# Six of 32 drives of a state-space scan made by GpSimd from broadcast rows of B

## The chip, the cores and the metric

The kernel runs on one core of a Trainium2 chip (trn2). The metric is the device time of one execution, in microseconds. A profile is one execution taken by the hardware profiler. Engines are TensorE (PE, its weight loads PEld), VectorE (DVE), ScalarE (ACT), GpSimd (POOL) and SyncE (SP), which here only issues DMAs.

## What is computed

A model of six blocks over x of 4 sequences by 1024 tokens by 128 channels: a gated feed-forward, a selective state-space block, the feed-forward again, a mixture of experts, attention, the mixture again. The change lies in the state-space block, which is a part of the kernel's first stage. Its core, for 256 inner channels and 16 states a channel:

```python
delta = softplus(dt + b_dt)
A = -exp(A_log)
def step(h, inp):
    dlt_t, B_t, C_t, x_t = inp
    dA = exp(dlt_t[:, :, None] * A)
    h = h * dA + dlt_t[:, :, None] * B_t[:, None, :] * x_t[:, :, None]
    y_t = einsum('bdn,bn->bd', h, C_t)
    return h, y_t
```

## The kernel before

The first stage is macaron_phase. The 4096 tokens are cut in 8 chunks of 512 (CHUNKS), two to a sequence. The 256 inner channels lie on 128 partitions in two blocks (NB = 2), and each has 16 states (NS). A tile is one chunk, one block and one state: 128 channels by 512 tokens. A chunk has PER = 32 tiles, the stage 256 (TILES). Tile i belongs to chunk i // 32; its number in the chunk is t = i % 32.

For each tile there are six steps, each on its own engine:

- spread (L1087, TensorE): a matmul with a one-hot column of pick repeats row n of B over 128 partitions, into one of two PSUM banks (BANK_DRIVE + i % 2). Its input bc holds B and C in two parts, so that a fast form of fp32 keeps the precision.
- drive (L871, VectorE): that bank times u = delta * xc, back into the bank.
- decays (L646, ScalarE): exp(delta * A) into one of six buffers, four tiles ahead.
- scan (L884, VectorE): the recurrence along the 512 tokens, state = decay * state + drive, from SBUF (decay) and PSUM (drive), into one of four state buffers. In the odd chunks it starts from carry.
- read_state (L464 and L468, GpSimd): in the even chunks first a copy of the last column into carry, then state times the row of C, into one of four read buffers (they lie in taps_in). GpSimd can't make the drive in place of VectorE as long as B lies in PSUM, as it reads SBUF here throughout.
- accumulate (L1092, TensorE): four transposing matmuls add the product to y in PSUM, two tiles late (LAG).

The row of C comes by DMA. store_c (L383) writes C of a chunk, 16 rows of 512, to c_rows in DRAM, at t = 24 of the chunk before; load_c (L391, from SyncE's queue) reads one row back, repeated over all partitions, 256 KB, into one of four c_all buffers, once the read four tiles earlier is done.

The order on every engine is written out by hand: a loop over i, with the other work of the stage hung on fixed t. Chunk w is scanned while chunk w + 1 (m) is convolved and projected, the first feed-forward of chunk w + 2 (c) is made, and the end of chunk w - 1 (p) is finished. In VectorE's list: t = 1 and 17 gate_z (L893, waits for the last sums of a block), 7 add_x and statistics, 8 and 14 gate_mix (L858), 18 and 23 ffn_add with statistics, 20 bc_low. In TensorE's: the convolution (L1040) at t = 0 to 3 and 6, 7, 9, 10, projections at 4, 5, 11, 15, 16, 18, 20. In GpSimd's: the products that make delta and u at t = 21 to 31 (for chunk 0 also at 2 to 5). Before the loop GpSimd has rest(1) (L426).

The later stages (routing, experts, attention) are left as they are. In the routing stage VectorE's L1467 compares two tensors in SBUF while GpSimd's L1352 multiplies two others.

## Time and profile before

| | us |
|---|---|
| median of 3 runs | 2104.04 |
| lowest, highest | 2101.65, 2104.12 |
| the profiled execution | 2100.87 |
| its span, first to last instruction | 2099.1 |
| VectorE busy in the span | 1355.3 (65%) |
| TensorE busy | 1750.7 (83%) |
| GpSimd busy | 804.3 (38%) |
| ScalarE busy | 1022.4 (49%) |

The page of the profile gives these shares over the whole span, and stages with different limits are mixed in them. The scan loop runs from 61 to 718 us, the routing stage begins at about 754. A row of the timeline gives the start, the time that the instruction took, its engine, line and tiles, and in brackets how long the engine sat idle before it and what ended that.

### The profile page before, as it was taken

To read this page: it belongs to the slowest core of one execution; us is meant where nothing else is said; L and a number is where in the kernel's file an instruction comes from. 1 tells how busy PE (TensorE), PEld (TensorE's weight loads), DVE (VectorE), ACT (ScalarE), POOL (GpSimd) and SP (SyncE) were. 2 spreads that over 40 slices of the span, in tenths; PEclk is the share of its full clock that TensorE was granted. 3 is DMA by queue.
4 is the path that set the end of the run, shared out by engine and by line. 5 is a ranking of instruction groups with operands and counts; after the bars stand their busy time and mean duration, and the time that the engine had idled before them with its cause. 6 is when DMAs were issued, how large, how long until landed. Compare 5 with 4: busy or idle time off the path is not lost. (4 is left out here: it accounts for less than half of the span.)

```text
span 2099.1 us, 38888 instructions
## 1 busy us (share of the span) xinstructions
PE 1750.7 (83%) x11130; PEld 1416.6 (67%) x11131; DVE 1355.3 (65%) x2948; ACT 1022.4 (49%) x2217; POOL 804.3 (38%) x881
## 2 busy tenths in 40 slices
PE   6799989889888736888279999999999999639883
PEld 4555646546554435777168898998898898638772
DVE  3688788888888636333636767767767767573334
ACT  5967676676674413555133433433433433315551
POOL 0675775766657406777110010010001000047773
PEclk9879789799785656999579999999999999759997
DMA  2233333333333230112300000000000000101115
GB/s 77 91 108 105 103 103 105 108 98 114 101 101 119 72 136 25 48 49 48 83 1 1 0 0 0 0 0 0 0 0 0 0 0 0 40 10 49 48 49 136
DMA packets 83024, 111.69 MB, mean 53 GB/s; under 512 B 11546, under 2 KB 44766, under 8 KB 82432
## 3 DMA queue, kind: packets, MB, share of 16 engines
q1 hardware_dynamic: 72864, 91.39, 14.8%
q0 software_dynamic: 9216, 17.85, 3.2%
q10 hardware_dynamic: 864, 1.51, 0.2%
q8 instruction: 35, 0.57, 0.1%
q14 instruction: 45, 0.37, 0.1%
HBM read 95.76 MB, written 15.99 MB: 53 GB/s over the span
## 5 line engine op out<-in xcount | busy, mean ns | idle before, releaser
L1945 ACT ACTIVATE attn_probs<-attn_ps_s,attn_neg_max 128x128 f32<-128x128 f32 (+7 forms) x258 | 190.8, 740 | 368.9 <-DVE attn_neg_max L1983 283.3
L468 POOL TENSOR_TENSOR taps_in<-mac_state,mac_c_all 128x512 f32<-128x512 f32 x256 | 326.2, 1275 | 114.7 <-DVE mac_state L884 114.5
L1868 PE MATMUL attn_ps_o<-attn_v,attn_pT 128*128 x2304 | 303.4, 277 | 2.3 <-issue 1.4
L1868 PEld LDWEIGHTS attn_ps_o<-attn_v,attn_pT 128*128 128x128 f32 x2304 | 277.5, 192 | 7.8 <-issue 5.8
L1842 PE MATMUL attn_ps_s<-attn_xk,attn_y 128*128 (+1 forms) x1158 | 268.0, 358 | 1.1 <-ACT attn_probs L1945 1.1
L1983 DVE TENSOR_REDUCE attn_neg_max<-attn_ps_s 128x1 f32<-128x128 f32 (+7 forms) x258 | 194.2, 753 | 75.0 <-PE attn_ps_s L1844 73.4
L1792 POOL CAST attn_m<-attn_m_all 128x256 fp32r (+1 forms) x33 | 13.2, 401 | 546.6 <-PE attn_ps_p L1812 544.5
L1613 ACT ACTIVATE experts_hT<-experts_ps_h,experts_b 128x128 f32<-128x128 f32 x576 | 164.6, 369 | 104.1 <-PE experts_ps_h L1580 104.1
L646 ACT ACTIVATE mac_decay<-mac_delta,neg_a 128x512 f32<-128x512 f32 x256 | 175.8, 714 | 77.2 <-DVE mac_state L884 75.9
L1842 PEld LDWEIGHTS attn_ps_s<-attn_xk,attn_y 128*128 128x128 f32 x1158 | 195.3, 190 | 26.3 <-issue 1.3
L871 DVE TENSOR_TENSOR mac_bank<-mac_u,mac_bank 128x512 f32<-128x512 f32 x256 | 174.1, 680 | 54.5 <-PE mac_bank L1087 52.0
L1092 PE MATMUL mac_bank<-ident,taps_in 128*128 128x128 f32 x1024 | 201.0, 332 | 4.4 <-POOL taps_in L468 4.4
L2020 DVE COPY attn_pT<-attn_ps_t 128x512 f32<-128x512 f32 (+3 forms) x384 | 198.5, 545 | 2.7
L1087 PE MATMUL mac_bank<-mac_bc,mac_pick 64*128 64x512 f32 x256 | 154.4, 604 | 51.7 <-DVE mac_state L884 49.6
L1092 PEld LDWEIGHTS mac_bank<-ident,taps_in 128*128 128x128 f32 x1024 | 133.5, 165 | 77.1 <-issue 57.9
L884 DVE TENSOR_TENSOR_SCAN mac_state<-mac_decay,mac_carry,mac_bank 128x512 f32<-128x512 f32 x128 | 163.8, 1280 | 12.7 <-issue 1.3
L1552 POOL DMA_INDIRECT expert_rows<-experts_ys,target x144 | 151.6, 1053 | 50.1 <-issue 39.6
L1856 PE MATMUL attn_ps_t<-ident,attn_probs 128*128 128x128 f32 x1152 | 169.9, 275 | 0.0
L1590 PE MATMUL experts_ps_y<-w,experts_hT 128*128 x1152 | 165.1, 286 | 0.9 <-ACT experts_hT L1613 0.9
L1580 PE MATMUL experts_ps_h<-experts_xT,experts_w 128*128 128x128 f32 x1152 | 164.6, 287 | 0.1
L884 DVE TENSOR_TENSOR_SCAN mac_state<-mac_decay,mac_bank 128x512 f32<-128x512 f32 x128 | 156.2, 1221 | 12.2 <-issue 0.9
L1540 POOL DMA_INDIRECT experts_xs<-token_rows,source x144 | 140.8, 978 | 54.2 <-issue 37.5
(251 smaller groups left out, 2888.3 us busy)
## 6 DMA issues: line engine op xcount, KB each, us to landing
mac_c_all<-c_rows SPq DMA_DIRECT2D x256, 256.0 KB, 3.2
combine_rows<-expert_rows SPq DMA_DIRECT2D x32, 256.0 KB, 5.4
w<-in_w SPq DMA_DIRECT2D x2, 2048.0 KB, 10.0
experts_xs<-token_rows,source POOLq DMA_INDIRECT x144, 2.5
expert_rows<-experts_ys,target POOLq DMA_INDIRECT x144, 2.3
x<-in_hidden SPq DMA_DIRECT2D x8, 256.0 KB, 5.4
token_rows<-mac_stage SPq DMA_DIRECT2D x8, 256.0 KB, 3.8
token_rows<-ln_stage SPq DMA_DIRECT2D x8, 256.0 KB, 2.7
```

The costliest lines, as they stand in the source:

```text
L468: pool.tensor_tensor(read[:, i % READS, :], state[:, i % STATES, :], c_all[:, i % CSLOTS, :], ALU.mult)\
L646: act.activation(decay[:, i % DECAYS, :], delta[:, q % 2, blk, :], ACT.Exp, scale=g.neg_a[:, blk, n:n + 1]).then_inc(decay_ready, 1)
L871: dve.tensor_tensor(bank[:, BANK_DRIVE + i % 2, :], u[:, q % 2, blk, :], bank[:, BANK_DRIVE + i % 2, :], ALU.mult).then_inc(driven, 1)
L884: dve.tensor_tensor_scan(state[:, i % STATES, :], decay[:, i % DECAYS, :], bank[:, BANK_DRIVE + i % 2, :], initial, ALU.mult, ALU.add).the ...
L1092: last = pe.matmul(bank[:, BANK_Y, j * P:(j + 1) * P], source[:, j * P:(j + 1) * P], ident[:, :], start=(first and j == 0), stop=final, is ...
L1590: last = pe.matmul(ps_y[:, m, 0:D], hT[:, m, c, :], g.w2[:, bass.ds(e * F + c * D, D)], start=(c == 0), stop=(c == FC - 1))
L1842: pe.matmul(ps_s[:, i % 2, lo:wide], y[:, slot, one, i * P:(i + 1) * P], xk[:, b % 2, two, lo:wide], start=(k == 0), stop=(hi < n and k == 2))
L1856: last = pe.transpose(ps_t[:, u % 2, (j - lo) * P:(j - lo + 1) * P], probs[:, s % 2, j * P:(j + 1) * P], g.ident[:, :])
L1868: last = pe.matmul(ps_o[:, 0:D], pT[:, s % 2, j * P:(j + 1) * P], v[:, G % 2, j, (s // TB) * D:(s // TB + 1) * D], start=(j == 0), stop=(j ...
L1945: act.activation(probs[:, s % 2, 0:n], ps_s[:, s % 2, 0:n], ACT.Exp, bias=neg_max[:, s % 2:s % 2 + 1], accum_out=row_sum[:, s % 4:s % 4 + ...
L1983: dve.tensor_reduce(neg_max[:, s % 2:s % 2 + 1], ps_s[:, s % 2, 0:(s % TB + 1) * P], AX.X, ALU.max, negate=True).then_inc(max_ready, 1)
L2020: dve.tensor_copy(pT[:, s % 2, lo * P:hi * P], ps_t[:, u % 2, 0:(hi - lo) * P])\
```

## The change

In each chunk the tiles 3, 6, 9, 12, 15 and 18 (HAND) get their drive in another way: SyncE loads row n of B, repeated over the partitions, into one of two buffers b_all; GpSimd multiplies it by u into one of two buffers hand_drive, both in SBUF; the scan takes its input from there. These 48 tiles have no spread and no drive on VectorE. The other tiles keep both, and take turns on the two banks by a count of their own (spread_no). The drive by GpSimd of tile i + 1 stands ahead of the read of tile i. Its load is queued when the hand tile before it has its row of C queued, or at t = 0 for the first of a chunk. store_c writes all 32 rows of B and C. Several waits count accordingly.

```diff
+        HAND = (3, 6, 9, 12, 15, 18)
+        HAND_TILES = [i for i in range(TILES) if i % PER in HAND]
+        hand_no = {i: k for k, i in enumerate(HAND_TILES)}
+        spread_no = {i: k for k, i in enumerate(i for i in range(TILES) if i % PER not in HAND)}
+        spread_tile = list(spread_no)
...
+        b_all = s_.sb("b_all", [P, 2, CH])
+        hand_drive = s_.sb("hand_drive", [P, 2, CH])
...
-                sp.dma_start(c_rows[m % 2, :, :], c_own[NS:BC, :]).then_inc(c_stored, 16)
+                sp.dma_start(c_rows[m % 2, :, :], c_own[:, :]).then_inc(c_stored, 16)
...
+            def load_b(i):
+                q, blk, n = where(i)
+                k = hand_no[i]
+                sp.wait_ge(c_stored, 16 * (q + 1))
+                if k >= 2:
+                    sp.wait_ge(hand_driven, k - 1)
+                sp.dma_start(b_all[:, k % 2, :],
+                             c_rows[q % 2, n:n + 1, :].to_broadcast([P, CH])).then_inc(b_in[k % 2], 16)
...
             store_c(0)
+            load_b(HAND_TILES[0])
             for i in range(TILES):
                 load_c(i)
+                if i in hand_no and hand_no[i] + 1 < len(HAND_TILES) and i % PER != HAND[-1]:
+                    load_b(HAND_TILES[hand_no[i] + 1])
                 w, t = divmod(i, PER)
+                if w > 0 and t == 0:
+                    load_b(i + HAND[0])
...
+            def drive_by_hand(i):
+                q, blk, n = where(i)
+                k = hand_no[i]
+                pool.wait_ge(b_in[k % 2], 16 * (k // 2 + 1))
+                pool.wait_ge(u_ready, 2 * q + blk + 1)
+                if k >= 2:
+                    pool.wait_ge(scanned, HAND_TILES[k - 2] + 1)
+                pool.tensor_tensor(hand_drive[:, k % 2, :], u[:, q % 2, blk, :], b_all[:, k % 2, :], ALU.mult)\
+                    .then_inc(hand_driven, 1)
...
             for i in range(TILES):
+                if i + 1 in hand_no:
+                    drive_by_hand(i + 1)
                 read_state(i)
...
             def scan(i):
                 q, blk, n = where(i)
                 dve.wait_ge(decay_ready, i + 1)
-                dve.wait_ge(driven, i + 1)
+                if i in hand_no:
+                    dve.wait_ge(hand_driven, hand_no[i] + 1)
+                    source = hand_drive[:, hand_no[i] % 2, :]
+                else:
+                    dve.wait_ge(driven, spread_no[i] + 1)
+                    source = bank[:, BANK_DRIVE + spread_no[i] % 2, :]
...
-                drive(i)
+                if i not in hand_no:
+                    drive(i)
                 scan(i)
...
-                if i >= 2:
-                    pe.wait_ge(scanned, i - 1)
-                pe.matmul(bank[:, BANK_DRIVE + i % 2, :], pick[:, n:n + 1].to_broadcast([2 * BC, P]),
+                k = spread_no[i]
+                if k >= 2:
+                    pe.wait_ge(scanned, spread_tile[k - 2] + 1)
+                pe.matmul(bank[:, BANK_DRIVE + k % 2, :], pick[:, n:n + 1].to_broadcast([2 * BC, P]),
...
-                if i + 1 < TILES:
+                if i + 1 < TILES and i + 1 not in hand_no:
                     spread(i + 1)
```

## Rows read from the trace of the kernel before

**Rows 1.** Stretch of the scan loop: us; busy us (x instructions) by engine; clock, DMA, GB/s.
```profile
61.00:718.00 657.00, 577.08 (x2523) 368.24 (x2523) 549.22 (x761) 450.38 (x721) 431.11 (x494) 0.82 0.36 105
```

**Rows 2.** Groups by line and form: busy us, mean ns of one, idle before.
```profile
L871 DVE TENSOR_TENSOR mac_bank<-mac_u,mac_bank 128x512 f32<-128x512 f32 x256 | 174.1, 680 | 54.5 <-PE mac_bank L1087 52.0 <-POOL mac_u L457 2.3
L884 DVE TENSOR_TENSOR_SCAN mac_state<-mac_decay,mac_carry,mac_bank 128x512 f32<-128x512 f32 x128 | 163.8, 1280 | 12.7 <-issue 1.3
L884 DVE TENSOR_TENSOR_SCAN mac_state<-mac_decay,mac_bank 128x512 f32<-128x512 f32 x128 | 156.2, 1221 | 12.2 <-issue 0.9
...
L468 POOL TENSOR_TENSOR taps_in<-mac_state,mac_c_all 128x512 f32<-128x512 f32 x256 | 326.2, 1275 | 114.7 <-DVE mac_state L884 114.5 <-issue 0.2
```

**Rows 3.** Timeline of VectorE in the last chunk: start, us, instruction.
```profile
670.64 0.67 DVE L871 TENSOR_TENSOR mac_bank<-mac_u,mac_bank 128x512 f32<-128x512 f32 x1
671.40 1.28 DVE L884 TENSOR_TENSOR_SCAN mac_state<-mac_decay,mac_carry,mac_bank 128x512 f32<-128x512 f32 x1
672.60 0.67 DVE L871 TENSOR_TENSOR mac_bank<-mac_u,mac_bank 128x512 f32<-128x512 f32 x1
```

**Rows 4.** Timeline of GpSimd, in the first chunk and in the last.
```profile
68.80 1.26 POOL L426 TENSOR_TENSOR mac_xn<-xnT,mac_xn 128x512 fp32r<-128x512 f32 x1 [6.76 <-ACT mac_xn L578]
...
672.76 1.27 POOL L468 TENSOR_TENSOR taps_in<-mac_state,mac_c_all 128x512 f32<-128x512 f32 x1 [0.69 <-DVE mac_state L884]
```

**Rows 5.** Waits of VectorE from 145 to 710 us: total, times, longest.
```profile
DVE mac_bank L871 <- PE mac_bank L1087: 38.9, 38, 3.8
DVE mac_gated L893 <- PE mac_bank L1092: 25.1, 13, 3.2
```

**Rows 6.** Timeline of VectorE in chunk 4: scans 2, 3, 6, 15; drives 5, 7, 12, 14.
```profile
402.97 1.22 DVE L884 TENSOR_TENSOR_SCAN mac_state<-mac_decay,mac_bank 128x512 f32<-128x512 f32 x1
...
404.87 1.22 DVE L884 TENSOR_TENSOR_SCAN mac_state<-mac_decay,mac_bank 128x512 f32<-128x512 f32 x1
...
408.68 0.70 DVE L871 TENSOR_TENSOR mac_bank<-mac_u,mac_bank 128x512 f32<-128x512 f32 x1 [0.69 <-PE mac_bank L1087]
...
411.80 1.22 DVE L884 TENSOR_TENSOR_SCAN mac_state<-mac_decay,mac_bank 128x512 f32<-128x512 f32 x1
...
413.81 0.69 DVE L871 TENSOR_TENSOR mac_bank<-mac_u,mac_bank 128x512 f32<-128x512 f32 x1 [0.79 <-PE mac_bank L1087]
...
426.16 0.70 DVE L871 TENSOR_TENSOR mac_bank<-mac_u,mac_bank 128x512 f32<-128x512 f32 x1 [0.19 <-PE mac_bank L1087]
...
430.87 0.70 DVE L871 TENSOR_TENSOR mac_bank<-mac_u,mac_bank 128x512 f32<-128x512 f32 x1 [0.80 <-PE mac_bank L1087]
...
434.21 1.22 DVE L884 TENSOR_TENSOR_SCAN mac_state<-mac_decay,mac_bank 128x512 f32<-128x512 f32 x1
...
440.89 0.69 DVE L893 TENSOR_TENSOR mac_gated<-mac_bank,mac_zsT 128x512 f32<-128x512 f32 x1 [1.59 <-PE mac_bank L1092]
```

**Rows 7.** Timeline of TensorE in chunk 4: spread of tile 7, the next, spread of 16.
```profile
413.29 0.49 PE L1087 MATMUL mac_bank<-mac_bc,mac_pick 64*128 64x512 f32 x1
413.71 0.66 PE L1092 MATMUL mac_bank<-ident,taps_in 128*128 128x128 f32 x4
...
432.93 0.50 PE L1087 MATMUL mac_bank<-mac_bc,mac_pick 64*128 64x512 f32 x1 [0.50 <-DVE mac_state L884]
```

**Rows 8.** DMA issues: count, KB each, median us from issue to landing.
```profile
mac_c_all<-c_rows SPq DMA_DIRECT2D x256, 256.0 KB, 3.2
```

**Rows 9.** Timeline of VectorE in the routing stage: L1467 the first and the second time.
```profile
784.82 1.36 DVE L1467 TENSOR_TENSOR route_in_tile<-route_tile_of,route_row_hi 128x1152 bf16<-128x1152 f32 x1
...
788.30 3.27 DVE L1467 TENSOR_TENSOR route_in_tile<-route_tile_of,route_row_hi 128x1152 bf16<-128x1152 f32 x1
```

**Rows 10.** Timeline of GpSimd in the routing stage.
```profile
786.33 4.02 POOL L1352 TENSOR_TENSOR route_tile_part<-route_in_tile,route_choice_tile 128x1152 bf16<-128x1152 bf16 x1 [29.45 <-DVE route_in_tile L1467]
```

**Rows 11.** Timeline of GpSimd in chunk 4: the copy of tile 2's last column.
```profile
404.25 0.18 POOL L464 COPY mac_carry<-mac_state 128x1 f32<-128x1 f32 x1 [3.69 <-DVE mac_state L884]
```

More of the change, by code:

```diff
@@ L337, in macaron_phase @@
         c_in = [s_.sem(f"c_in{k}") for k in range(CSLOTS)]
+        b_in = [s_.sem(f"b_in{k}") for k in range(2)]
+        hand_driven = s_.sem("hand_driven")
         dt_ready = s_.sem("dt_ready")
@@ L391, in load_c @@
                 sp.dma_start(c_all[:, i % CSLOTS, :],
-                             c_rows[q % 2, n:n + 1, :].to_broadcast([P, CH])).then_inc(c_in[i % CSLOTS], 16)
+                             c_rows[q % 2, NS + n:NS + n + 1, :].to_broadcast([P, CH])).then_inc(c_in[i % CSLOTS], 16)
+            def load_b(i):
[6 more added lines that the diff above has]
+                             c_rows[q % 2, n:n + 1, :].to_broadcast([P, CH])).then_inc(b_in[k % 2], 16)
             def keep_rows(p):
@@ L418, in _ @@
                 sp.wait_ge(c_in[k], 16 * len(range(k, TILES, CSLOTS)))
+            for k in range(2):
+                sp.wait_ge(b_in[k], 16 * len(range(k, len(HAND_TILES), 2)))
         @block.gpsimd
@@ L455, in make_u @@
                 if m >= 2:
-                    pool.wait_ge(driven, PER * (m - 1))
+                    pool.wait_ge(driven, (PER - len(HAND)) * (m - 1))
+                    pool.wait_ge(hand_driven, len(HAND) * (m - 1))
                 pool.tensor_tensor(u[:, m % 2, blk, :], delta[:, m % 2, blk, :], xc[:, m % 2, blk, :],
                                    ALU.mult).then_inc(u_ready, 1)
+            def drive_by_hand(i):
[7 more added lines that the diff above has]
+                    .then_inc(hand_driven, 1)
             def read_state(i):
@@ L608, in split_bc @@
                 if m >= 2:
-                    act.wait_ge(b_spread, PER * (m - 1))
+                    act.wait_ge(b_spread, (PER - len(HAND)) * (m - 1))
                 act.activation(bc[:, m % 2, :], bank[0:2 * BC, 1, :], ACT.Copy).then_inc(bc_split, 1)
@@ L869, in drive @@
                     dve.wait_ge(u_ready, 2 * q + blk + 1)
-                dve.wait_ge(b_spread, i + 1)
-                dve.tensor_tensor(bank[:, BANK_DRIVE + i % 2, :], u[:, q % 2, blk, :], bank[:, BANK_DRIVE + i % 2, :],
-                                  ALU.mult).then_inc(driven, 1)
+                k = spread_no[i]
+                dve.wait_ge(b_spread, k + 1)
+                at = BANK_DRIVE + k % 2
+                dve.tensor_tensor(bank[:, at, :], u[:, q % 2, blk, :], bank[:, at, :], ALU.mult).then_inc(driven, 1)
             def scan(i):
@@ L883, in scan @@
                     initial = carry[:, blk, n:n + 1]
-                dve.tensor_tensor_scan(state[:, i % STATES, :], decay[:, i % DECAYS, :],
-                                       bank[:, BANK_DRIVE + i % 2, :], initial, ALU.mult, ALU.add).then_inc(scanned, 1)
+                dve.tensor_tensor_scan(state[:, i % STATES, :], decay[:, i % DECAYS, :], source, initial,
+                                       ALU.mult, ALU.add).then_inc(scanned, 1)
             def gate_z(U):
@@ L1084, in spread @@
                     pe.wait_ge(bc_ready, q + 1)
-                if i >= 2:
-                    pe.wait_ge(scanned, i - 1)
-                pe.matmul(bank[:, BANK_DRIVE + i % 2, :], pick[:, n:n + 1].to_broadcast([2 * BC, P]),
+                k = spread_no[i]
+                if k >= 2:
+                    pe.wait_ge(scanned, spread_tile[k - 2] + 1)
+                pe.matmul(bank[:, BANK_DRIVE + k % 2, :], pick[:, n:n + 1].to_broadcast([2 * BC, P]),
                           bc[:, q % 2, :], start=True, stop=True).then_inc(b_spread, 1)
@@ L2060, in program @@
         g.token_rows = nc.dram_tensor("token_rows", (B * L, D), F32, kind="Internal").ap()
-        g.c_rows = nc.dram_tensor("c_rows", (2, NS, CH), F32, kind="Internal").ap()
+        g.c_rows = nc.dram_tensor("c_rows", (2, BC, CH), F32, kind="Internal").ap()
         g.expert_rows = nc.dram_tensor("expert_rows", (2 * B * L, D), F32, kind="Internal").ap()
```

## The prediction

> **What bounds the kernel now.** I read the stretches first, then the groups by line, the waits of VectorE, and last the instructions in order of time. The first stage's scan loop takes 657 us of the span; VectorE is busy for 549 of them (84%), TensorE for 577, GpSimd for 431 [rows 1]. Each of the 256 tiles puts a drive (0.68 us) and a scan (1.22 or 1.28 us) on VectorE, and a read (1.275 us) on GpSimd [rows 2]. Where VectorE has nothing else, the loop runs at its pace: drives start 1.96 us apart, each 0.08 us before the scan ahead of it has ended, and GpSimd reads the state 0.08 us after that end, having sat idle for 0.69 us [rows 3, 4]. So there GpSimd has 0.69 us free in 1.96, and one more product of 1.275 does not fit into the gap of one tile.
>
> The mean tile takes 657 / 256 = 2.57 us, not 1.96. The rest is other work of VectorE, and waiting. Between 145 and 710 us VectorE waits 38.9 us for the spread (L1087) and 25.1 us for the last sums ahead of the gate (L893) [rows 5]. In a middle chunk (chunk 4, whose tile 2 is scanned at 402.97) the waits for the spread are at tiles 5, 7, 12 and 14 [rows 6]: from tile 2 to tile 14 it is TensorE, with the convolutions of the next chunk, that sets the pace; its first wait for VectorE comes only at 432.93 [rows 7]. This matters: an engine that is waited for only until tile 14 can give back only its own shortened work there.
>
> **The sum is made against the profiled execution:** 2100.87 us, a span of 2099.1 and 1.8 around it. The median of the three runs, 2104.04, lies 3.2 above it, so 3.2 is added at the end.
>
> **What is removed.** 48 drives leave VectorE (six a chunk), 48 x 0.68 = 33 us [rows 2]. With the wait behind it a removed drive is worth 0.76 us (1.96 less a scan of 1.28, and 0.08 of overlap) [rows 3], 36.5 us in all, if the scan starts at once. 48 spreads leave TensorE; a spread holds it about 0.43 us (the spread at 413.29, the next product at 413.71) [rows 7], some 2 us a chunk.
>
> **What is added.** GpSimd makes 48 products of the read's form and size: 48 x 1.275 = 61 us [rows 2]. The SyncE queue issues 48 more broadcasts of 256 KB; the 256 that are there land in 3.2 us [rows 8]. Each load for a tile is queued about three tiles ahead (6 us or more), behind a load of C, waits for a hand drive that is long done, and its data is wanted only then: nothing. What is queued behind it are the loads of C, which are issued when the read four tiles earlier ends and are wanted four tiles of 1.96 less a read later, 6.6 us; twice the landing of 3.2 would still just fit. The stored block grows from 32 to 64 KB: nothing, it is stored eight tiles ahead, but for the first chunk, where GpSimd is held anyway by its product at 68.80 [rows 4]. Should these covers fail, the first one to show would be a read that waits for its C, at up to 1 us each.
>
> **Where the added product stands.** It is put ahead of the read of the tile before it. Let T be the end of the scan two tiles before hand tile h, with VectorE at its own pace. GpSimd: the read of h-2 from T+0.08 to T+1.35, the hand drive to T+2.63, then at once the read of h-1, whose scan ended at T+1.96, to T+3.90. VectorE could start scan h at T+1.9, sees the hand drive at about T+2.7, and would end at T+3.98; before it ended at T+3.92. So in a run of plain tiles the removed drive is replaced by an equal wait, and the gain is nothing even before the next point.
>
> **The point that decides.** Scan h now reads two tiles from SBUF, decay and hand_drive, while every other scan reads one of them from PSUM; and GpSimd's read is under way. The scan loop of before never has that pair. The routing stage does: the comparison L1467, two inputs in SBUF, takes 1.36 us at 784.82 with GpSimd idle, and 3.27 us at 788.30, where GpSimd's product runs from 786.33 to 790.35 [rows 9, 10]. It ends at 791.57, which is 1.22 us after GpSimd ends: it stood still and then ran almost its whole length (1.36 less 0.14). I take that for scan h as well. Then it doesn't end at T+3.98 but at 3.90 + 1.28 - 0.14 = T+5.04: 1.1 us later than before. If it starts first, GpSimd is the one that waits, which costs little.
>
> The Trainium skill has this as a rule (SBUF — State Buffer, section Who interferes with whom): a VectorE instruction with two SBUF inputs and a GpSimd one that reads SBUF share a read interface, and the one that comes second blocks for the whole of the other. By that rule the trace agrees, with the 3.27 against 1.36 us above; it is the rule that speaks against this change.
>
> **Tile by tile, middle chunk 4** (ends of scans before and after, from [rows 6]).
> - Tile 3: scan 2 ends at 404.19 after a long wait at the gate, the hand drive is ready, scan 3 can start at 404.11, ahead of GpSimd's copy at 404.25 [rows 6, 11]. 0.76 gained.
> - Tile 6: the read of tile 2 waits for scan 3 and ends at 406.7, those of 3 and 4 at 409.4, the hand drive at 410.7, the read of 5 at 412.1; scan 6, ready by 410.2, ends 1.07 after that (its 1.22 less the start), at 413.1 (before 413.02). But the spread of tile 7, 413.29, comes two spreads (0.86) earlier, so drive 7 starts at 413.04 in place of 413.81: 0.77 gained, held.
> - Tile 9: the work after tile 7 gives GpSimd time; the read of tile 8 blocks scan 9 for 0.8 us, about what the drive cost. Still 0.77 gained.
> - Tile 12: plain tiles, 1.1 lost: ends at 428.5 (before 428.17).
> - Tile 14 waited 0.80 for its spread; four spreads fewer take that wait away: 0.6 gained.
> - Tile 15: the mix after scan 14 hides part; ends at 435.5 (before 435.43). Nothing.
> - Tile 18: VectorE waits for the gate at 440.89, which TensorE's sums set; one spread less and an earlier chain bring it 0.8 forward, scan 18 stands until the read of 17 ends at 441.6 and ends at 442.7 (before 443.5). 0.8 gained.
>
> Tiles 19 to 31 have no hand drive and move with the rest. So a middle chunk gives 0.75 us; odd ones, without the copy, come to about the same. Five such chunks (1 to 5): 3.8 us. Chunk 6 has less other work on TensorE: 0. Chunk 7 has no convolutions, tiles 6, 12 and 15 each lose 1.1, tile 9 gives 0.76 back, 3 and 18 about cancel: 2.5 lost. Chunk 0 starts with GpSimd late (68.80) [rows 4] and two more products of delta in its queue at tiles 2 to 5: 1.5 lost. Sum: 3.8 - 2.5 - 1.5 = 0.2 gained. 2100.9 - 0.2 = 2100.7, and 3.2 more: **2104**. Each chunk's figure is good to about 0.7, so this case alone reaches from 2098 to 2110.
>
> **Bounds.** From above: no cover at all, 48 x 1.1 = 53 us slower. From below: all 48 drives gone free, 36.5 faster. Both are far off, as TensorE covers both ways.
>
> **Rivals.**
> - No blocking for the scan (that it takes two cycles an element may leave room). Tile 6 then ends at 411.9, 9 at 420.6, 12 at 426.5, 15 at 432.9, 18 at 440.5: 3 us a chunk, 4 in the last two, 2 in the first: 25 us, 2079. For: no row shows a scan beside GpSimd with both inputs in SBUF. Against: rows 9 and 10. 17%.
> - VectorE gets in between GpSimd's copy L464 and its read, in the chunks that begin a sequence (0, 2, 4, 6), where the copy (0.18 us) [rows 11] stands between hand drive and read. Then tiles 6, 12, 15 lose nothing there, some 1.7 us a chunk: 7 us, 2097. 13%.
> - Slower: GpSimd becomes the pacer. If TensorE's shorter list does not bring the spreads forward (its chain held by ScalarE and the gates), the middle chunks lose 0.8 instead of gaining 0.75, chunk 6 1.5, chunk 7 4, chunk 0 3: 12.5 us, 2116. It decides from the point at which a spread is no longer what VectorE waits for after tiles 6 and 12. For: plain tiles already cost 1.1 each. Against: no idle on TensorE up to 432. 20%.
> - My case: 50%.
>
> **Numbers.** The range is 2080 to 2118: out of it are half of the first rival (8%) and the end of the last (7%). The measurement tells about 0.2% from no change, 4.2 us, so same means 2099.8 to 2108.2. My case's 50% are 34 same, 6 faster and 10 slower, as its reach goes a little over both bounds. Faster: 17 + 12 + 6 = 35%; slower: 20 + 10 = 30%; same 35%, with the end of the second rival that lies within the bound.
>
> **What would show it.** Right: 48 scans that read hand_drive, many of which show about 2.4 us or end 1.1 us after a read's end, while a few (tile 3) take 1.28; reads that take up to 2.5 us just behind them; fewer and shorter waits for L1087; VectorE's busy time hardly lower, as blocked scans count as busy. Wrong: all 48 at 1.28 (first rival, and a wait for GpSimd ahead of them), or a loop longer by 10 us with waits of L884 for GpSimd and none for L1087 (last rival).

## The result, and the profile of the changed kernel

| | before | changed |
|---|---|---|
| median, us (10 runs each) | 2102.49 | 2107.24 |
| lowest and highest, us | 2097.39, 2104.12 | 2104.84, 2111.62 |
| profiled execution, us | 2100.87 | 2108.34 |
| its span, us | 2099.1 | 2106.6 |
| mean granted clock of TensorE | 0.878 | 0.866 |

The ratio is 1.0026, with a 95% interval of 1.0018 to 1.0034: slower by 5.5 us, 3.8 at the least (the two medians lie 4.75 apart). The forecast was no change, 2104; its range, 2080 to 2118, holds the time, but the kernel did get slower, clear of the noise.

The page of the changed kernel: busy time by engine, the granted clock by slice, and the two kinds of loads that matter (count, KB each, us to landing).

```profile
PE 1743.7 (83%) x11082; PEld 1420.9 (67%) x11083; DVE 1359.8 (65%) x2900; ACT 1021.6 (48%) x2217; POOL 867.3 (41%) x929
...
PEclk9779879888796656999679999999999999759997
...
mac_c_all<-c_rows SPq DMA_DIRECT2D x256, 256.0 KB, 3.3
mac_b_all<-c_rows SPq DMA_DIRECT2D x48, 256.0 KB, 3.6
```

The scan loop of the changed kernel as one stretch (columns as in [rows 1]), and its groups of instructions by line and shape (columns as in [rows 2]).

```profile
61.00:721.00 660.00, 564.91 (x2475) 368.94 (x2475) 555.19 (x713) 450.08 (x721) 494.93 (x542) 0.80 0.41 123
```

```profile
L928 DVE TENSOR_TENSOR_SCAN mac_state<-mac_decay,mac_carry,mac_bank 128x512 f32<-128x512 f32 x104 | 133.1, 1280 | 9.8 <-issue 0.4
L928 DVE TENSOR_TENSOR_SCAN mac_state<-mac_decay,mac_bank 128x512 f32<-128x512 f32 x104 | 126.9, 1220 | 9.7 <-issue 0.4
L928 DVE TENSOR_TENSOR_SCAN mac_state<-mac_decay,mac_hand_drive 128x512 f32<-128x512 f32 x24 | 51.6, 2148 | 14.3 <-POOL mac_hand_drive L493 13.5 <-issue 0.8
L928 DVE TENSOR_TENSOR_SCAN mac_state<-mac_decay,mac_carry,mac_hand_drive 128x512 f32<-128x512 f32 x24 | 47.6, 1983 | 8.3 <-POOL mac_hand_drive L493 7.2 <-ACT mac_decay L684 0.7
L911 DVE TENSOR_TENSOR mac_bank<-mac_u,mac_bank 128x512 f32<-128x512 f32 x208 | 140.7, 676 | 44.8 <-PE mac_bank L1133 42.1 <-POOL mac_u L483 2.3
L493 POOL TENSOR_TENSOR mac_hand_drive<-mac_u,mac_b_all 128x512 f32<-128x512 f32 x48 | 61.9, 1289 | 0.0
L504 POOL TENSOR_TENSOR taps_in<-mac_state,mac_c_all 128x512 f32<-128x512 f32 x256 | 328.2, 1284 | 84.6 <-DVE mac_state L928 82.1 <-PE mac_bank L1138 2.3 <-issue 0.2
```

Three things to see. The 208 scans that read their drive from PSUM last what all lasted before [rows 2]. The 48 that read hand_drive last 2.15 and 1.98 us, together 51.6 + 47.6 = 99.2 us, where 24 x 1.22 + 24 x 1.28 = 60.0 would do: 39.2 us more. And VectorE is busy for longer than before, 555 against 549 us [rows 1], though 48 x 0.68 us of its work have gone to GpSimd (431 to 495 us).

The waits from 61 to 725 us, of VectorE and then of TensorE (us in total, times, longest):

```profile
DVE mac_bank L911 <- PE mac_bank L1133: 42.1, 21, 4.6
DVE mac_state L928 <- POOL mac_hand_drive L493: 20.7, 23, 3.9
DVE mac_gated L937 <- PE mac_bank L1138: 18.7, 11, 2.5
...
PE mac_bank L1133 <- DVE mac_state L928: 39.9, 27, 3.1
PE mac_bank L1138 <- POOL taps_in L504: 28.1, 31, 2.8
```

A wait for GpSimd is new on VectorE, 20.7 us.

**Where the time went.** I set the ends of the scans of both traces against each other, tile by tile. From the end of the first scan to that of the last, the loop grew from 653.7 to 657.1 us (+3.4); the rest of the stage, from there to its last instruction, from 30.3 to 34.1 (+3.8); all that follows, +0.3. These make the 7.5 us between the two spans. By chunk, and cut at tile 21:

| us, changed less before | 0 | 1 | 2 | 3 | 4 | 5 | 6 | 7 |
|---|---|---|---|---|---|---|---|---|
| whole chunk | +4.4 | +1.8 | +1.5 | −1.7 | +1.3 | +0.1 | −5.1 | +1.0 |
| up to tile 21 | +4.3 | 0.0 | −2.1 | −1.7 | −2.2 | −2.1 | −3.0 | +1.4 |
| tiles 22 to 24 | 0.0 | +1.9 | +3.6 | 0.0 | +3.6 | +2.2 | −2.1 | −0.3 |

So up to tile 21, where all six hand drives are, chunks 2 to 6 did gain; in chunks 2, 4 and 5 tiles 22 to 24 took all or more of it back, and chunk 1, which had gained nothing, lost there too. Chunk 0 lost most.

**Plain tiles.** VectorE and then GpSimd around hand tile 6 of chunk 7, in order of time:

```profile
680.95 1.28 DVE L928 TENSOR_TENSOR_SCAN mac_state<-mac_decay,mac_carry,mac_bank 128x512 f32<-128x512 f32 x1
682.97 2.21 DVE L928 TENSOR_TENSOR_SCAN mac_state<-mac_decay,mac_carry,mac_hand_drive 128x512 f32<-128x512 f32 x1 [0.73 <-POOL mac_hand_drive L493]
```

```profile
681.58 1.30 POOL L493 TENSOR_TENSOR mac_hand_drive<-mac_u,mac_b_all 128x512 f32<-128x512 f32 x1
682.81 1.28 POOL L504 TENSOR_TENSOR taps_in<-mac_state,mac_c_all 128x512 f32<-128x512 f32 x1
```

The hand drive ends at 682.88, the scan starts 0.09 us later, and by then the read is under way. The read ends at 684.09; 1.28 less 0.14 more is 685.23, and the scan ends at 685.18. That is the sum of the prediction's deciding point, to 0.05 us.

Even chunks are no better. In chunk 4 a copy does stand between hand drive and read, and scan 12 starts in the same 10 ns as the read, yet it is blocked:

```profile
430.69 2.35 DVE L928 TENSOR_TENSOR_SCAN mac_state<-mac_decay,mac_hand_drive 128x512 f32<-128x512 f32 x1 [0.91 <-POOL mac_hand_drive L493]
```

```profile
430.55 0.18 POOL L500 COPY mac_carry<-mac_state 128x1 f32<-128x1 f32 x1
430.69 1.27 POOL L504 TENSOR_TENSOR taps_in<-mac_state,mac_c_all 128x512 f32<-128x512 f32 x1
```

**Chunk 0.** GpSimd's queue at its tile 3:

```profile
72.69 1.27 POOL L493 TENSOR_TENSOR mac_hand_drive<-mac_u,mac_b_all 128x512 f32<-128x512 f32 x1
73.92 0.17 POOL L500 COPY mac_carry<-mac_state 128x1 f32<-128x1 f32 x1
74.06 1.28 POOL L504 TENSOR_TENSOR taps_in<-mac_state,mac_c_all 128x512 f32<-128x512 f32 x1
75.30 2.19 POOL L457 TENSOR_TENSOR mac_low_bits<-mac_ex,mac_low_bits 128x512 f32<-128x512 f32 x1
```

Two reads that had piled up behind the product at 68.73 (at 70.10 and 71.46) come first, so the hand drive ends at 73.96. Scan 3 waits 2.03 us for it, is blocked (2.35 us) and ends at 76.42, where it ended at 74.03 before. The last row shows the other direction: GpSimd's product at 75.30, begun while that scan was on, lasts 2.19 us, where the same product took 1.27 before.

**Tiles 22 to 24.** TensorE's spreads in chunk 4, changed kernel, then kernel before:

```profile
451.83 0.70 PE L1133 MATMUL mac_bank<-mac_bc,mac_pick 64*128 64x512 f32 x1 [2.87 <-DVE mac_state L928]
455.45 1.41 PE L1133 MATMUL mac_bank<-mac_bc,mac_pick 64*128 64x512 f32 x1
461.25 0.79 PE L1133 MATMUL mac_bank<-mac_bc,mac_pick 64*128 64x512 f32 x1
```

```profile
448.09 0.50 PE L1087 MATMUL mac_bank<-mac_bc,mac_pick 64*128 64x512 f32 x1 [1.30 <-DVE mac_state L884]
450.10 0.80 PE L1087 MATMUL mac_bank<-mac_bc,mac_pick 64*128 64x512 f32 x1
453.20 0.50 PE L1087 MATMUL mac_bank<-mac_bc,mac_pick 64*128 64x512 f32 x1
```

And stretches (columns as in [rows 1]), of the changed kernel first: these tiles, and the end of the stage; then of the kernel before.

```profile
451.80:462.00 10.20, 10.17 (x34) 7.15 (x34) 6.30 (x7) 5.43 (x10) 6.80 (x9) 0.51 0.26 93
720.70:754.80 34.10, 18.39 (x63) 12.92 (x61) 5.62 (x22) 11.34 (x19) 2.10 (x5) 0.50 0.02 7
```

```profile
447.00:462.00 15.00, 10.42 (x62) 7.39 (x63) 14.12 (x24) 12.34 (x20) 10.04 (x14) 1.00 0.29 97
717.30:747.60 30.30, 14.61 (x63) 9.90 (x61) 5.65 (x23) 11.31 (x19) 2.11 (x5) 0.73 0.03 8
```

Scan 18 of this chunk was blocked and scan 19, which releases the first of these spreads, ends late: TensorE stood idle for 2.87 us ahead of that spread, and for 1.30 us ahead of the same one before. Then its granted clock is 0.51, the level of 1.2 GHz, for some 10 us, and it is busy without a gap (10.17 of 10.20). VectorE waits there for a spread:

```profile
462.07 0.70 DVE L911 TENSOR_TENSOR mac_bank<-mac_u,mac_bank 128x512 f32<-128x512 f32 x1 [3.17 <-PE mac_bank L1133]
```

**The end of the stage.** Here 63 instructions of TensorE take 18.39 us at 0.50, against 14.61 at 0.73. That is 3.8 us, as much as that part grew. Its work is a chain of short steps, with no other work to hide a slower one.

A second set of runs of the changed kernel (a1_after) shows that this is its schedule and not chance.

> The changed kernel once more, beside the others of this call on one chip, so that they can be compared with it and not only with the kernel before. Expected: 1.002 to 1.0035 of the kernel before. If the half clock of TensorE at tiles 20 to 23 is a matter of the schedule and not of one execution, it stands in this profile too, in chunks 1, 2, 4 and 5; if it is chance, in other chunks.

Measured: ratio 1.0038 [1.0024, 1.0052], a little over what was expected. Its profiled loop takes 656.3 us, tiles 22 to 24 lose 2.0, 3.5, 3.6 and 2.2 us in the same four chunks, the end of the stage again 3.8.

**A gain ahead of the hand tiles.** Of what chunks 1 to 5 gain up to tile 21, 8.2 us, tile 2 alone has 3.4 (0.4, 1.3, 0.4, 1.2 and 0.2), though the first hand tile is 3. There VectorE waits at the gate for TensorE. In chunk 4, before and then changed, that wait and four of TensorE's products just ahead of it:

```profile
401.58 0.69 DVE L893 TENSOR_TENSOR mac_gated<-mac_bank,mac_zsT 128x512 f32<-128x512 f32 x1 [3.17 <-PE mac_bank L1092]
399.25 1.06 PE L1003 MATMUL mac_bank<-ident,mac_stage 128*128 128x128 f32 x4
```

```profile
406.39 0.69 DVE L937 TENSOR_TENSOR mac_gated<-mac_bank,mac_zsT 128x512 f32<-128x512 f32 x1 [1.99 <-PE mac_bank L1138]
404.75 0.60 PE L1048 MATMUL mac_bank<-ident,mac_stage 128*128 128x128 f32 x4
```

The same products take 1.06 us before and 0.60 now: TensorE is back at its full clock sooner in the chunk (granted in the 2 us behind tile 1's scan: 0.50 before, 1.00 now). Experiments 3 and 4, without a blocked scan, have this gain too (chunk 4: 1.1 and 1.3 us). Tiles 3 to 21 of the five chunks gain the other 4.8 us.

### The profile page after: what moved, and what is told of

Its sections match the earlier page's. It is cut to its first block and busy times, and to the rows that moved or that the text cites. A ratio compares the mean times of both kernels' runs of the same rounds, so it can differ in the third digit from the quotient of the medians.

```text
span 2106.6 us, 38947 instructions
## 1 busy us (share of the span) xinstructions
PE 1743.7 (83%) x11082; PEld 1420.9 (67%) x11083; DVE 1359.8 (65%) x2900; ACT 1021.6 (48%) x2217; POOL 867.3 (41%) x929
## 5 line engine op out<-in xcount | busy, mean ns | idle before, releaser
L1838 POOL CAST attn_m<-attn_m_all 128x256 fp32r (+1 forms) x33 | 13.1, 400 | 548.5 <-PE attn_ps_p L1858 546.5
L1138 PEld LDWEIGHTS mac_bank<-ident,taps_in 128*128 128x128 f32 x1024 | 138.6, 169 | 101.3 <-POOL taps_in L504 52.2
L911 DVE TENSOR_TENSOR mac_bank<-mac_u,mac_bank 128x512 f32<-128x512 f32 x208 | 140.7, 676 | 44.8 <-PE mac_bank L1133 42.1
L1133 PE MATMUL mac_bank<-mac_bc,mac_pick 64*128 64x512 f32 x208 | 133.9, 646 | 40.9 <-DVE mac_state L928 39.9
L2038 DVE SCALAR_TENSOR_TENSOR x<-attn_ps_o,attn_inv_sum,x 128x128 f32 x256 | 88.4, 345 | 108.0 <-PE attn_ps_o L1914 106.2
L1626 PEld LDWEIGHTS experts_ps_h<-experts_xT,experts_w 128*128 128x128 f32 x1152 | 142.5, 195 | 5.3 <-issue 1.2
```

The costliest lines, as they stand in the source:

```text
L1138: last = pe.matmul(bank[:, BANK_Y, j * P:(j + 1) * P], source[:, j * P:(j + 1) * P], ident[:, :], start=(first and j == 0), stop=final, is ...
L1626: last = pe.matmul(ps_h[:, m, c * P:(c + 1) * P], w1[:, m, c * P:(c + 1) * P], xT[:, m, :], start=True, stop=True)
```

## The experiments

Loop means from the end of the first scan to that of the last in the profiled execution: 653.7 before, 657.1 changed. Ratios are to the kernel before, on the same chip, with 95% intervals. Edits are to the changed kernel unless it is said otherwise.

**1. Blocking without GpSimd's product.** In the kernel before, VectorE writes the drives of the 48 tiles to SBUF; no instruction is added.

```diff
-                dve.tensor_tensor(bank[:, BANK_DRIVE + i % 2, :], u[:, q % 2, blk, :], bank[:, BANK_DRIVE + i % 2, :],
+                dve.tensor_tensor(to, u[:, q % 2, blk, :], bank[:, BANK_DRIVE + i % 2, :],
...
-                                       bank[:, BANK_DRIVE + i % 2, :], initial, ALU.mult, ALU.add).then_inc(scanned, 1)
+                                       source, initial, ALU.mult, ALU.add).then_inc(scanned, 1)
```

> The kernel before, with one edit: the drives of the 48 tiles stay on VectorE, but are written to a buffer in SBUF, so that 48 scans have two inputs in SBUF. GpSimd, TensorE and the DMAs have what they had. Blocking (my account): in plain tiles scan h is ready 0.69 us after the scan ahead of it, when GpSimd's read has run for 0.6 or 0.5; it stands until the read ends, and ends 0.5 to 0.65 us later than before; tiles 9 and 15, where the mix comes first, lose 0.1, tile 18 mostly nothing. Mean of the 48 scans 1.5 to 1.7 us; the whole 4 to 13 us slower than before (2100 to 2113 beside 2102 is possible where TensorE covers it). Rival (the two inputs cost nothing, the loss comes from waiting for GpSimd's product or from TensorE): the 48 scans take 1.22 and 1.28, time within 0.2% of before.

Measured: ratio 1.0011 [1.0002, 1.0021], some 2 us where 4 to 13 were expected; loop 656.2 (+2.5). The groups of these scans:

```profile
L897 DVE TENSOR_TENSOR_SCAN mac_state<-mac_decay,mac_own_drive 128x512 f32<-128x512 f32 x24 | 36.7, 1528 | 2.2
L897 DVE TENSOR_TENSOR_SCAN mac_state<-mac_decay,mac_carry,mac_own_drive 128x512 f32<-128x512 f32 x24 | 36.4, 1519 | 2.2
```

A second operand in SBUF is enough to lengthen a scan beside GpSimd's read: 1.53 for 1.22, 1.52 for 1.28, which is 73.1 - 60.0 = 13.1 us in all. The loop grew by 2.5 only, since in every chunk but the last the tiles behind, above all 5, 7 and 14, which had waited for their spreads, gave as much back. The blocking is milder than in the changed kernel because nothing holds GpSimd back: at tile 6 of chunk 4 its read starts at 411.20, 0.91 us ahead of the scan, so that little of it is left when the scan is blocked (1.45 us).

**2. The added work alone.** In the kernel before: all 48 loads and products, results unused.

```diff
+                if i + 1 in hand_no:
+                    drive_by_hand(i + 1)
```

> The kernel before, with the 48 loads of B and the 48 products on GpSimd added, which no scan uses; spreads and drives as before. Blocking: no scan has two inputs in SBUF, so scans stay at 1.22 and 1.28; reads come up to 0.7 us late at the tiles behind a product and catch up: 0 to 4 us slower than before. Rival (GpSimd's added work, or the DMA traffic, is itself what makes the changed kernel slower): 5 us or more slower.

Measured: ratio 1.0003 [0.9993, 1.0012], loop 653.4, no chunk off by more than 0.2 us, with this on GpSimd:

```profile
L493 POOL TENSOR_TENSOR mac_hand_drive<-mac_u,mac_b_all 128x512 f32<-128x512 f32 x48 | 61.8, 1287 | 0.0
```

61.8 us of GpSimd and 48 broadcasts cost nothing. This speaks against the rival in which GpSimd paces the loop.

**3. The removed work alone.** No loads, no products; the 48 scans read the PSUM bank of the tile ahead, so y is wrong. A spread into that bank waits one scan longer.

```diff
-                    dve.wait_ge(hand_driven, hand_no[i] + 1)
-                    source = hand_drive[:, hand_no[i] % 2, :]
+                    source = bank[:, BANK_DRIVE + spread_no[i - 1] % 2, :]
```

> The changed kernel without its added work: no loads of B and no product on GpSimd; the 48 scans read the PSUM bank of the tile ahead of them (so y is not the reference's), and 48 spreads and drives are left out. It shows what the removal alone is worth. By my account each removed drive is worth 0.76 us where VectorE sets the pace and nothing where TensorE does: 15 to 28 us below the kernel before. If the half clock of TensorE comes from its lighter load, it shows here as well (windows at 0.5 at tiles 20 to 23 in some chunks, 2 to 4 us each), and the gain is 8 to 18. Rival (the order of waits on the two banks, and not blocking, costs the time): less than 5 us are gained.

Measured: ratio 0.9818 [0.9800, 0.9836], loop 615.2: 38.5 us gained, 0.80 a tile, where I had expected 15 to 28. My account had a removed drive worth nothing wherever TensorE sets the pace; this says otherwise.

**4. Everything but the second operand in SBUF.** Loads, products and waits stay; only what the 48 scans read, and the longer wait of a spread for that bank, are as in experiment 3; y is wrong here too.

```diff
-                    source = hand_drive[:, hand_no[i] % 2, :]
+                    source = bank[:, BANK_DRIVE + spread_no[i - 1] % 2, :]
```

> The changed kernel with all its work and all its waits, but the 48 scans read the PSUM bank of the tile ahead in place of hand_drive (y is not the reference's), so that no scan has two inputs in SBUF. It parts blocking from waiting. Loops so far: 656 to 657 us (changed), 615.2 (removed work alone). Blocking account: scans at 1.22 and 1.28, those that wait for the product start when it is done and not when the next read is, which is 1.1 us less at each of about 38 tiles: loop 625 to 640, and some 20 us below the kernel before, as my first rival had it. Rival (waiting for the product behind GpSimd's reads is most of the cost): loop 648 or more.

Measured: ratio 0.9833 [0.9816, 0.9849], loop 618.2, below the 625 to 640 expected. All 48 scans take 1.20 to 1.28 us, and the wait for GpSimd is still there:

```profile
DVE mac_state L928 <- POOL mac_hand_drive L493: 17.7, 17, 4.1
```

This is the experiment that settles the cause. It is 3.0 us from experiment 3: waiting 17.7 us for GpSimd costs 3.0, as most of it takes the place of other waits (chunk 7 alone takes 3.8 more, and chunk 1 takes 1.5 less, as experiment 3 loses at its tile 23). It is 38.9 us from the changed kernel, from which it differs in where the operand lies, and in TensorE's longer wait for that bank, which could only hold it up. So the loop's account is 653.7 - 38.5 (removed work) + 3.0 (added work and waits) + 38.9 (blocking, with what follows from it) = 657.1.

**5. An operand moved the other way.** The output is complete here: for the 48 tiles ScalarE writes the decay, one tile ahead, into the PSUM bank that the tile's drive no longer uses. For that the banks alternate strictly again, as before the change.

```diff
+                act.activation(bank[:, BANK_DRIVE + i % 2, :], delta[:, q % 2, blk, :], ACT.Exp,
+                               scale=g.neg_a[:, blk, n:n + 1]).then_inc(hand_decayed, 1)
...
-                dve.tensor_tensor_scan(state[:, i % STATES, :], decay[:, i % DECAYS, :], source, initial,
+                dve.tensor_tensor_scan(state[:, i % STATES, :], factor, source, initial,
```

> The changed kernel, complete, with the product one tile ahead as in the change, but for the 48 tiles ScalarE writes the decay into the tile's PSUM bank, which has no spread in it, once the scan two tiles earlier is done; the scan then reads decay from PSUM and hand_drive from SBUF, one input from each. Blocking account: no scan is blocked, all 48 at 1.2 to 1.3 us, waits for hand_drive as in e10 (about 18 us), loop 618 to 626 (e10: 618.2), whole 0.983 to 0.988 of the kernel before. Rival (a decay made only one tile ahead comes late behind ScalarE's other work, or TensorE waits, as the banks alternate strictly again): scans wait for ScalarE, loop 630 or more.

Measured: ratio 0.9882 [0.9863, 0.9901], loop 628.5, between the 618 to 626 of my account and the 630 of the rival.

```profile
L941 DVE TENSOR_TENSOR_SCAN mac_state<-mac_bank,mac_carry,mac_hand_drive 128x512 f32<-128x512 f32 x24 | 30.6, 1276 | 7.1 <-POOL mac_hand_drive L494 5.8 <-ACT mac_bank L691 1.2
L941 DVE TENSOR_TENSOR_SCAN mac_state<-mac_bank,mac_hand_drive 128x512 f32<-128x512 f32 x24 | 29.2, 1217 | 13.1 <-POOL mac_hand_drive L494 8.7 <-ACT mac_bank L691 4.4
```

The same product in the same SBUF buffer, at the same place in GpSimd's queue, and no scan is blocked: it is the pair of SBUF inputs, not the buffer. The loop is 10.3 us longer than in experiment 4. New waits for the decay of ScalarE (5.6 us) can be part of it, the strict turns of the banks another; no run takes them apart.

**6. The product earlier in GpSimd's queue**, two or three tiles ahead instead of one.

```diff
-                if i + 1 in hand_no:
-                    drive_by_hand(i + 1)
+                if i + 3 in hand_no:
+                    drive_by_hand(i + 3)
```

> The changed kernel, with GpSimd's product three tiles ahead of its scan in place of one. Blocking: the product is done before the scan ahead of h ends, scan h starts 0.08 us before that end and so ahead of GpSimd's read; 40 or more of the 48 scans take 1.22 to 1.28 us, no waits for hand_drive, and the loop (657.1 us from the first scan's end to the last one's) falls to 630 to 645; the whole 10 to 28 us below the kernel before. If the half clock of TensorE is the larger part of the loss, the scans are short as well but TensorE, with longer idle stretches, stays at half speed longer, and only 0 to 10 us are gained on the kernel before. Rival (GpSimd is the pacer): 61 us more work on it, no gain at all.

> The changed kernel with GpSimd's product two tiles ahead. In plain tiles it is done 1.3 us before the scan ahead of h ends, but GpSimd, one product behind, is then still in the read of h-2, to 0.06 us after scan h could start: scan h stands for 0.1 to 0.2 us at most, and VectorE is the first to get in. Loop within 4 us of that with three tiles ahead (636.2), whole 0.992 to 0.995 of before. Rival (it needs the third tile to catch up, the block of 1.1 us stays at half of the tiles): loop 645 or more.

Measured: three ahead 0.9934 [0.9915, 0.9952], loop 636.2; two ahead 0.9907 [0.9890, 0.9923], loop 633.5. Three ahead:

```profile
L493 POOL TENSOR_TENSOR mac_hand_drive<-mac_u,mac_b_all 128x512 f32<-128x512 f32 x48 | 72.0, 1499 | 0.0
L928 DVE TENSOR_TENSOR_SCAN mac_state<-mac_decay,mac_carry,mac_hand_drive 128x512 f32<-128x512 f32 x24 | 39.7, 1654 | 0.0
L928 DVE TENSOR_TENSOR_SCAN mac_state<-mac_decay,mac_hand_drive 128x512 f32<-128x512 f32 x24 | 39.7, 1652 | 2.9 <-POOL mac_hand_drive L493 2.9
```

The wait for GpSimd is all but gone, and the scans come down from 2.15 and 1.98 us to 1.65 (two ahead: 1.67 and 1.60). At other tiles GpSimd is now the one that stands still: its product lasts 1.50 us for 1.29. The time came as I had thought, but not by the way: nearly all scans should have taken 1.22 to 1.28, and at tiles 9 and 15 of chunks 1 to 6 they still take 1.9 to 2.4. The same holds two ahead, where I had expected VectorE to be the first to get in. Ahead of both stands the mix (L896, 0.72 us) on VectorE, and in that time GpSimd's next read starts first.

**7. None in chunk 0.** Three ahead, hand drives from chunk 1 on (42 tiles).

```diff
-        HAND_TILES = [i for i in range(TILES) if i % PER in HAND]
+        HAND_TILES = [i for i in range(1 * PER, TILES) if i % PER in HAND]
```

> GpSimd's product three tiles ahead, and none in chunk 0 (42 tiles in place of 48). In e2 chunk 0 came out 4.5 us longer than before, as GpSimd is late there (its product for x_lo ends at 70 us, and the two for delta stand in its list). If GpSimd's lateness is the cause, chunk 0 goes back to its time before, and the whole is 3 to 5 us below e2, 0.990 to 0.993 of the kernel before. Rival (chunk 0 is long because of the loads and the clock): it stays over by 2 us or more.

Measured: 0.9884 [0.9868, 0.9901], loop 631.6. Chunk 0 goes from +4.5 (three ahead, with its hand drives) to −0.2. Chunk 7 is 1.9 us longer than with hand drives in chunk 0, and one of its scans shows why, below with what GpSimd did:

```profile
628.27 4.30 DVE L928 TENSOR_TENSOR_SCAN mac_state<-mac_decay,mac_carry,mac_hand_drive 128x512 f32<-128x512 f32 x1
```

```profile
626.52 3.71 POOL L504 TENSOR_TENSOR taps_in<-mac_state,mac_c_all 128x512 f32<-128x512 f32 x3
630.20 1.29 POOL L493 TENSOR_TENSOR mac_hand_drive<-mac_u,mac_b_all 128x512 f32<-128x512 f32 x1
```

The scan did not get in when the read that was on at its start had ended, nor behind the next one: it ends 1.08 us after the product that follows them.

**8. Other tiles.** As 7, with tiles chosen from the trace of experiment 6.

```diff
-        HAND = (3, 6, 9, 12, 15, 18)
+        HAND = (3, 6, 8, 11, 13, 19)
```

> As e8 (three ahead, none in chunk 0), with other tiles: 3, 6, 8, 11, 13 and 19 in place of 3, 6, 9, 12, 15 and 18. At tiles 9 and 15 the mix of the convolutions stands between two scans for 0.65 us, so that GpSimd's read gets in first and the scan shows 1.9 to 2.0 and 2.0 to 2.4 us; tile 18 comes behind the gate. Ahead of tiles 8 and 19 the other work takes 1.8 and 2.6 us, and the read is over. Blocking account: 36 or more of 42 scans at 1.20 to 1.28, loop 2 to 8 us below the 631.6 of e8. Rival (TensorE sets the pace there anyway): within 2 us of e8.

Measured: 0.9871 [0.9855, 0.9888], loop 626.4, the best of the complete versions, though not told apart from 5 and 7. My expectation that 36 of 42 scans would be free of blocking missed: the means are 1.53 and 1.58 us, tile 19 alone is always free (1.19 to 1.26), and tile 11 takes 1.8 to 2.2.

**9. TensorE kept busy.** Six spreads without use, behind tile 19 of chunks 1 to 6, on the changed kernel (e3) and on three ahead (e5).

```diff
+                for _ in range(6):
+                    pe.matmul(bank[:, BANK_Z, :], pick[:, 0:1].to_broadcast([2 * BC, P]), bc[:, w % 2, :],
+                              start=True, stop=True)
```

> The changed kernel, with six useless spreads (into the bank of z, read by nobody) on TensorE at tile 19 of chunks 1 to 6, in the 2.9 us in which it idles. Clock account: TensorE's granted clock at tiles 20 to 23 stays full where it was half in chunks 1, 2, 4 and 5, tile 22 or 23 loses nothing there (it lost 2.2, 3.9, 3.9 and 2.3 us against the kernel before), and the loop becomes 3 to 9 us shorter than 657.1. Rival (the late spread at tile 23 comes from the order of waits, not from the clock): no change, or up to 2 us slower from the added work.

> GpSimd's product three tiles ahead, and the six useless spreads of e3 at tile 19. The run with the product ahead lost 2.3 and 0.8 us at tile 23 of chunks 1 and 2 with a late spread; clock account: these go, and at most 1 us comes in elsewhere, so the loop is 0 to 4 us below 636.2 (the loop of e2). Rival (the filler takes as much from TensorE's own work as the clock gives back, as the whole of e3 was no faster than the changed kernel): loop 636 to 640.

Measured: in e3's profile the loop takes 653.7 us, 3.4 less than without the filler (2.6 less than in a1_after). Tiles 22 to 24 of chunks 1, 2, 4 and 5 change by −0.3, +2.2, +2.2 and 0.0, where they had lost 1.9, 3.6, 3.6 and 2.2. The granted clock over these tiles goes from 0.81 and 0.82 to 1.00 in chunks 1 and 5, where nothing is lost any more, and only from 0.78 and 0.76 to 0.82 in chunks 2 and 4, where I had expected it full as well. In e5 the loop is 632.9, 3.3 less than three ahead without it, but half of that, 1.7, lies in chunk 0, which has no filler in either. So more work on TensorE makes the loop shorter in both pairs of profiles, by 1.7 to 3.4 us, which a queue alone can't do: the slow clock at tiles 22 to 24 costs a few us. The timed runs don't tell the pairs apart: 1.0032 [1.0020, 1.0043] for e3 beside 1.0026 and 1.0038 of the changed kernel, 0.9916 [0.9896, 0.9937] for e5 beside 0.9934 [0.9915, 0.9952].

## Why the prediction missed, and what in it held

**The step that failed** is "Tiles 19 to 31 have no hand drive and move with the rest". They did not: tiles 22 to 24 gave back 11.3 us in chunks 1, 2, 4 and 5. I had taken TensorE only as cover, with a fixed time for each product. Scans that end late make it stand idle, and its own work then runs at the level of 1.2 GHz. The same was left out for the end of the stage, which had no term at all and lost 3.8 us. Without these two the 7.5 us between the spans would be a gain of 7.6 (an estimate that leaves all else as it was). That three of the four chunks lose by the blocked scans is read from runs that differ in them: with all waits kept and no blocking (experiment 4) none of the four loses there. In chunks 2, 4 and 5 the spread behind scan 19 comes after 3.08, 2.87 and 2.82 us of idle TensorE in the changed kernel, and the granted clock of the 10 us behind scan 19 is 0.50, 0.51 and 0.66; in experiment 4 the idle time is 1.3 to 1.4 us and the clock 1.00. The row of chunk 4 there:

```profile
427.29 0.49 PE L1133 MATMUL mac_bank<-mac_bc,mac_pick 64*128 64x512 f32 x1 [1.31 <-DVE mac_state L928]
```

Chunk 1 is another matter: it lost 1.8 there in experiment 3 too, which has no blocked scan, behind an idle time of 1.35 us; and chunk 3 kept its full clock behind 1.89 us.

**A slip in the sum.** 3.8 - 2.5 - 1.5 is 0.2 lost, not 0.2 gained as I wrote. The working gives 2104.2; the forecast stays no change.

**Mis-sized terms** of the loop, all against the same profiled execution:
- Chunks 1 to 5: up to tile 21 they gained 0.0, 2.1, 1.7, 2.2 and 2.1, in all 8.2 us against the 3.8 of the sum. But 3.4 of them came at tile 2, for which the sum has no term; tiles 3 to 21 gained 4.8, so that the working tile by tile was 1.0 off. With tiles 22 to 31 the five chunks lost 3.1.
- Chunk 0: 4.4 lost, 1.5 predicted. I had seen GpSimd late at 68.80 [rows 4], but did not put the hand drive into its queue behind the two reads that wait there; tile 3 alone cost 2.5, and by tile 12 it was 3.6.
- Chunk 6: 5.1 gained, 0 predicted. Its waits for spreads, 7.4 us in eight places before, are 2.7 in two: I had put the shorter list of TensorE and the blocking as even without working it out. How much of the gain is the shorter list and how much TensorE's clock, 0.80 over the chunk before and 0.82 now, no run takes apart.
- Chunk 7: 1.0 lost, 2.5 predicted. The plain tiles went as written (6, 12 and 15 lost 1.0, 1.2 and 1.0), but tile 21 gave 1.7 back.
- These differ from the sum by +6.9, +2.9, −5.1 and −1.5, the end of the stage by +3.8 and the rest by +0.3: 7.3, the 7.5 measured less the 0.2 of the sum. Errors of both signs hid each other in the loop, and the range held the time for that reason too.
- The removed work is worth 38.5 us (experiment 3); the 36.5 that I gave as a bound from below was none, and TensorE in the middle chunks covered far less of it than I had thought.

**What held.** The deciding point, at its price: chunk 4's tile 12 lost 1.06, the plain tiles of chunk 7 1.0 to 1.2, for the 1.1 predicted. In chunk 4, tile 3 gained 0.78, tile 9 cost nothing, and tiles 14 and 18 gained 0.9 each (0.6 and 0.8 predicted); tiles 6 and 7 together gained 0.4, where 7 was to give back just what 6 lost, and tile 15 lost 0.7 (0.3 by the times of the working). The loads cost nothing (experiment 2). Blocking doesn't act 48 times: eight of the scans, five of them at tile 3, took 1.2 to 1.3 us.

That removed drives bring nothing at plain tiles even without the blocking holds in chunk 7 alone, where experiment 4 gains 1.2 and experiment 3, without the waits, 5.0. In the middle chunks the two gain the same to within 0.4 us (chunks 2 to 5: 4.9, 4.2, 5.4, 4.5 against 5.3, 4.5, 5.6, 4.5).

The Trainium skill (SBUF — State Buffer, section Who interferes with whom) has it that a VectorE instruction with two SBUF inputs and a GpSimd one that reads SBUF share a read interface, and the second waits out the first. The runs agree for scans, and in both directions: a scan of 1.28 us lasts 2.21 behind a read, and with the products earlier it is GpSimd's that lasts 1.50 for 1.29. With one of the two inputs in PSUM (experiments 4 and 5) nothing is left of it. In one respect the runs go beyond the rule: the scan of 4.30 us in experiment 7 stood not only for the instruction that was first, but for the two of GpSimd behind it as well.

**The rivals.** No blocking (2079): fell, every one of experiments 1, 4 and 5 speaks against it; it was also under-priced, 25 us for the 35.5 of experiment 4. VectorE slipping in behind the copy (2097): fell, scan 12 of chunk 4 and all its like in even chunks took 2.3 to 2.4 us. GpSimd as pacer (2116): its sign came true and its mechanism did not. GpSimd's added work costs nothing alone and 3.0 us with the waits.

**Open.** Why the clock at the end of the stage is at 0.50 all through, and 0.73 before, is not shown; no run changed that part alone. What the profiles do show is that its length goes with the clock, the instructions being the same: 29.9 to 30.3 us at 0.73 (before, experiments 2, 6 and 8, e5), 31.1 to 31.4 at 0.66 (1, 3, 4, 5 and 7), 33.2 at 0.55 (e3), 34.1 at 0.50 (both profiles of the changed kernel). So 3.0 of the 3.8 us are gone in experiment 4. Nor is it shown that a late start of one scan, without blocking, would bring the clock down, nor how much of the 38.9 us is the clock.

## What to carry to other kernels

Before an operand moves from PSUM to SBUF on VectorE, count the SBUF inputs of what reads it and look at what GpSimd does at that moment: here 48 scans that had one such input and now have two cost 39 us, as much as the 48 drives taken away had brought. If it must be, put the helper's product two or three tiles ahead in its queue, not just ahead of the read that will then run beside its user, and leave out the start, where the queue is full; or move the other operand to PSUM. And follow a change past the last tile that it touches: a few us of idle TensorE can come back as a slower clock, some tiles later.

## What was not expected of the hardware

- A scan blocked by GpSimd doesn't show as waiting but as busy, at up to 1.9 times its length in the changed kernel (2.35 for 1.22 us), and runs nearly its whole length after the other ends: 1.28 less 0.19 at 682.97, 1.22 less 0.14 at 430.69, where 1.36 less 0.14 was read for another operation [rows 9, 10]. It can also lose to several instructions of GpSimd in a row: 4.30 us for 1.28 in experiment 7, 3.58 for 1.22 two tiles ahead, at tile 6 of chunk 0.
- 17.7 us of waits for GpSimd cost 3.0, and 61.8 us more of its work nothing, while 39.2 us of blocked scans cost 38.9. In experiment 1, though, 13.1 us of blocking cost 2.5: that the two numbers are alike in the changed kernel is no rule.
- Useless products on TensorE shortened the profiled loop by 2.6 to 3.4 us in the changed kernel, and by 1.7 outside chunk 0 with the product three ahead; the timed runs do not show it.
- The broadcasts of C still land in 3.3 us (3.2 before [rows 8]) with 48 more beside them that take 3.6.
